# Reordering the first batches' VectorE queue in a cross-attention and mixture-of-experts kernel, with GpSimd's fourth weight split released later

## The chip, the cores and the metric

The kernel runs on one core of a Trainium2 chip, in one launch. The metric is the time of the whole launch in device microseconds; lower is better. Its engines are TensorE (PE in the rows, PEld for its weight loads), VectorE (DVE), ScalarE (ACT), GpSimd (POOL) and SyncE (SP, which only issues transfers). Each takes its instructions strictly in the order in which the program gives them, and waits on semaphores.

## The reference

`x` is (4, 512, 512) and `ctx_1024` is (4, 512, 256). Two residual stages follow one another.

```
q = ctx @ Wq.T + bq ; k = ctx @ Wk.T + bk
attention = softmax(q @ k.T)                       # 512 x 512 for each batch
x = x + layernorm(x) @ attention.T
h = layernorm(x)
logits = h @ gate_w.T ; the two best of 8 experts, their probabilities scaled to sum 1
moe    = sum over the chosen experts of  w * (silu(h @ w_gate) * (h @ w_up)) @ w_down
shared = (silu(h @ sw_gate) * (h @ sw_up)) @ sw_down       # 1408 wide
x = x + moe + shared * sigmoid(h @ shared_gate_w)
```

## The kernel before, in words

The work goes batch by batch (b or t, 0 to 3). Operands of large matmuls are kept as two 16-bit halves, a high one (a cast, made by ScalarE) and a low one (the value less the high one, made by VectorE); a product is three matmuls. The shared feed-forward block of a batch (`ffn_block(t)`) goes over eleven unit tiles j: a gate product, an up product and, two tiles late, a down product. Attention of batch t+1 is threaded into block t by hand-written tables. After the four blocks come 39 blocks of routed experts. Attention of batch 0 and most of that of batch 1 stand ahead of the first block, and all of the change lies there.

What the steps are called below, with their lines in the profile:

- `energy(b, n)` (L1416): one 128-row tile of q @ k.T on TensorE. `row_max(b, n)` (L966): its negated row maximum, VectorE. `exponential(b, n)` (L720): ScalarE.
- `scale_attn(b, n)`: three VectorE instructions, the sum scaled (L973), its reciprocal (L976), and the tile times it (L982).
- `statistics` (L936 and L946) and `variance` with `var_eps` (L949), then `inverse_deviation` on GpSimd (L609), then `normalize(which, b)` (L955), four tiles.
- `turn_x`, `turn_attn`, `turn_h_by_rows` (L1424, L1433, L1460): transposes on TensorE. `x_low`, `attn_low`, `h_low` (L961, L987, L999): low halves on VectorE, from PSUM. `h_high` (L734): the high halves of the first feed-forward rows on ScalarE.
- `project(b, i)` (L1407): q or k. `project(1, 1)` writes the PSUM bank that holds the turned gate weights, so TensorE waits there for the five VectorE steps of the gate split (L1186 to L1195, `gw_step` 5).
- `split_unit_tile(j)` for tiles 0 to 3 on GpSimd: a cast (L602) and a subtraction (L604), both over 128x1536 in SBUF. Tiles 0 and 1 are released by the fourth `attn_ready` of batch 0, that is by `scale_attn(0, 3)`.
- `mix(b, i)` (L1450) and `add_mix` (L993): attention's product and its addition.
- `read_logits` (L1029 and after) and `route`: the router on VectorE. They stand between gate(0) and the first `product(0)` (L1313) of block 0. In TensorE's queue gate(1) goes ahead without that product; up(1) waits for it.

TensorE's order around the change is: `energy(0, 0..3)`, `turn_x(0, 0)`, `turn_x(0, 1)`, `project(1, 0)`, `turn_x(0, 2)`, `turn_x(0, 3)`, the wait for the gate split, `project(1, 1)`, `turn_attn(0, 0..3)`, two energies, `mix(0, 0..3)`, and later `turn_h_by_rows(0)`, `turn_x(1, 2..3)`, gate(0), the router's product, up(0), gate(1), up(1).

Of the kernel before, what the change touches and what calls it, by code (L numbers as in the profile page):

```python
# [103 lines left out]
def build_xattn_moe(nc, x, ctx_in, w_q, b_q, w_k, b_k, gate_w, w_gate, w_up, w_down,  # L104
                    sw_gate, sw_up, sw_down, shared_gate_w, out, xs_dram):
    B, S, H = x.shape
    C = ctx_in.shape[2]
    E, _, I = w_gate.shape
    IS = sw_gate.shape[1]
    D = w_q.shape[0]  # L110
    RT = S // P
    KC = H // P
# [58 lines left out]
    with ExitStack() as stack:  # L171
# [3 lines left out]
        def sem(name):  # L175
            return stack.enter_context(nc.semaphore(name))
# [10 lines left out]
        def att_bank(b, stage, i):  # L187

            if stage == "h":
                return bank[(2, 0, 1, 3)[i]]  # L190
            if four_banks(b, stage):
                return bank[b * 4 + (2 if stage == "qk" else 0) + i]
            return bank[1] if stage == "assign" else bank[i % 2]
# [62 lines left out]
        def place(b):  # L256
            return borrowed_place if b == 1 else own_place
# [110 lines left out]
        normed_ready = [sem("normed_ready1"), sem("normed_ready2")]  # L368
# [10 lines left out]
        hhi_ready, hlo_ready = sem("hhi_ready"), sem("hlo_ready")  # L379
# [42 lines left out]
        def row_tile(b, i):  # L422
            return rows[b][:, i * H:(i + 1) * H]
# [137 lines left out]
        def _(pool):  # L561
# [45 lines left out]
            def inverse_deviation(which, b):  # L607
                pool.wait_ge(var_ready[which], b + 1)
                nc.gpsimd.tensor_tensor(rstd[:, which, :], var_eps[:, which, :], minus_half[:, :],  # L609
                                        ALU.pow).then_inc(rstd_ready[which], 1)  # L610
# [59 lines left out]
            pool.wait_ge(normed_ready[0], RT * 2)  # L670
            split_unit_tile(2)
            inverse_deviation(1, 0)
            pool.wait_ge(normed_ready[1], RT)
            for j in range(3, POOL_TILES):
                split_unit_tile(j)
            inverse_deviation(1, 1)
# [252 lines left out]
        def _(dve):  # L929
            def statistics(which, b):  # L930

                if which == 1:
                    dve.wait_ge(added, RT * b + RT)
                    nc.vector.memset(carrier[:, 1:2], 0.0)
                for i in range(RT):
                    op = nc.vector.bn_stats(stats[:, which, i, :], row_tile(b, i))  # L936
                op.then_inc(stats_done[which], 1)
                variance(which, b)
# [13 lines left out]
            def normalize(which, b):  # L952
                dve.wait_ge(rstd_ready[which], b + 1)
                for i in range(RT):
                    op = nc.vector.tensor_scalar(place(b).normed[:, i, :], row_tile(b, i), mean_var[:, which, i, 0:1],  # L955
                                                 rstd[:, which, i:i + 1], ALU.subtract, ALU.mult)
                    op.then_inc(normed_ready[which], 1)

            def x_low(b, c):
                dve.wait_ge(xhi_ready, KC * b + c + 1)  # L960
                nc.vector.tensor_tensor(place(b).xnT[:, LO, c, :], att_bank(b, "x", c)[:, :],  # L961
                                        place(b).xnT[:, HI, c, :], ALU.subtract).then_inc(xlo_ready, 1)

            def row_max(b, n):
                dve.wait_ge(energy_done, RT * b + n + 1)
                nc.vector.tensor_reduce(neg_max[:, n:n + 1], att_bank(b, "energy", n)[:, :], AX.X, ALU.max,  # L966
                                        negate=True).then_inc(max_ready, 1)

            def inverse_sum(b, n):

                one = slice(n, n + 1)
                dve.wait_ge(exp_done, RT * b + n + 1)
                nc.vector.tensor_scalar(sum_scaled[:, one], exp_sum[:, one], 1.0 / ATT_SCALE, None,  # L973
                                        ALU.mult).then_inc(sum_ready, 1)
                dve.wait_ge(sum_ready, RT * b + n + 1)
                nc.vector.reciprocal(inv_sum[:, one], sum_scaled[:, one]).then_inc(inv_ready, 1)  # L976

            def scale_attn(b, n):

                inverse_sum(b, n)  # L980
                dve.wait_ge(inv_ready, RT * b + n + 1)
                nc.vector.tensor_scalar(place(b).expo[:, n, :], place(b).expo[:, n, :], inv_sum[:, n:n + 1], None,  # L982
                                        ALU.mult).then_inc(attn_ready, 1)
# [13 lines left out]
            def h_low(c):  # L997
                dve.wait_ge(hhi_ready, c + 1)
                nc.vector.tensor_tensor(hT[:, 0, LO, c, :], att_bank(0, "h", c)[:, :],  # L999
                                        hT[:, 0, HI, c, :], ALU.subtract).then_inc(hlo_ready, 1)  # L1000
# [179 lines left out]
            dve.wait_ge(x0_loaded, 16)  # L1180
            statistics(0, 0)

            normalize(0, 0)
            gw_ps = bank[7][:, 0:KC * NL].rearrange("p (k e) -> p k e", k=KC)
            dve.wait_ge(gw_turned, 1)
            nc.vector.tensor_copy(gw3[:, :, 0, :], gw_ps).then_inc(gw_step, 1)  # L1186
# [6 lines left out]
                                    ALU.subtract).then_inc(gw_step, 1)  # L1193
            dve.wait_ge(gw_step, 4)
            nc.vector.tensor_copy(gw3[:, :, 2, :], gw_rest[:, 1, :, :]).then_inc(gw_step, 1)  # L1195
            row_max(0, 0)
            row_max(0, 1)
            scale_attn(0, 0)
            row_max(0, 2)
            scale_attn(0, 1)  # L1200
            row_max(0, 3)
            scale_attn(0, 2)
            x_low(0, 0)
            scale_attn(0, 3)
            for c in range(1, KC):
                x_low(0, c)
            for c in range(KC):
# [18 lines left out]
            row_max(1, 2)  # L1226
            row_max(1, 3)
            normalize(1, 0)
            scale_attn(1, 0)
            for c in range(KC):  # L1230
                h_low(c)
            scale_attn(1, 1)
            scale_attn(1, 2)
            dve.wait_ge(consts_ready, 3)
# [500 lines left out]
```

## Time and profile before

| | |
|---|---|
| median of 3 runs | 689.49 us (689.24 to 690.12) |
| profiled execution, its own time | 687.42 us |
| its span | 685.7 us |
| PE busy | 95% of the span |
| DVE busy | 44% |
| ACT busy | 33% |
| POOL busy | 23% |

The span is the time from the first to the last instruction in the trace. The share of an engine is over the whole span, so it says little of the first 60 us, where the engines take turns. Rows of the timeline read: start in us, length in us, engine, line, operation, what it writes and reads, and how many instructions were merged; in brackets the idle time before it and what ended that.

### The profile page before, as it was taken

To read this page: it belongs to the slowest core of one execution; us is meant where nothing else is said; L and a number is where in the kernel's file an instruction comes from. 1 tells how busy PE (TensorE), PEld (TensorE's weight loads), DVE (VectorE), ACT (ScalarE), POOL (GpSimd) and SP (SyncE) were. 2 spreads that over 40 slices of the span, in tenths; PEclk is the share of its full clock that TensorE was granted. 3 is DMA by queue.
4 is the path that set the end of the run, shared out by engine and by line. 5 is a ranking of instruction groups with operands and counts; after the bars stand their busy time and mean duration, and the time that the engine had idled before them with its cause. 6 is when DMAs were issued, how large, how long until landed. Compare 5 with 4: busy or idle time off the path is not lost.

```text
span 685.7 us, 10319 instructions
## 1 busy us (share of the span) xinstructions
PE 652.5 (95%) x3426; PEld 332.2 (48%) x3426; DVE 300.5 (44%) x703; ACT 228.6 (33%) x341; POOL 161.0 (23%) x134
## 2 busy tenths in 40 slices
PE   8889999999999999999999799999999999999990
PEld 5544444444444444444444344455555555555550
DVE  3899554525524445523559763452222222222220
ACT  3445053313710223620345353332223222223220
POOL 2560280005000004000435700013222222222221
PEclk9999999999999999999999999999999999999995
DMA  9531097222420314430367987348888888888852
GB/s 279 182 92 47 12 307 224 85 93 110 101 39 0 63 32 156 96 60 0 61 210 264 282 276 169 105 117 128 131 128 132 134 129 135 135 126 139 122 72 31
DMA packets 146899, 85.77 MB, mean 125 GB/s; under 512 B 109721, under 2 KB 131481, under 8 KB 146850
## 3 DMA queue, kind: packets, MB, share of 16 engines
q1 hardware_dynamic: 134722, 56.25, 36.0%
q0 software_dynamic: 10544, 27.30, 17.9%
q10 hardware_dynamic: 1584, 1.57, 0.7%
q8 instruction: 31, 0.51, 0.3%
q14 instruction: 18, 0.15, 0.1%
HBM read 32.76 MB, written 27.29 MB: 88 GB/s over the span
## 4 chain that ended last, share of the span: by engine, by line
PE 70%; issue 10%; DMA 7%; DVE 7%; SPq 1%; POOLq 1%; ACT 1%; POOL 1%; ACTq 0%
PE bank L1593 30%; PE bank L1608 16%; PE bank L1641 9%; PE bank L1668 6%; PE bank L1450 5%; DMA out<-staging,token_blk 4%; DMA hidden<-hT 2%; PE bank L1407 2%; DMA arena<-x 1%; PE bank L1416 1%; POOLq L652 1%; DVE arena L955 1%; DVE stats L936 1%; DVE arena L1287 1%; POOL out L657 1%
## 5 line engine op out<-in xcount | busy, mean ns | idle before, releaser
L1593 PE MATMUL bank<-hT,arena 128*128 128x512 f16 x1056 | 238.0, 379 | 5.7 <-DVE prod L1313 4.8
L1593 PEld LDWEIGHTS bank<-hT,arena 128*128 128x128 bf16 x1056 | 102.5, 98 | 132.0 <-DVE prod L1313 6.2
L1641 PE MATMUL bank<-arena,hx_odd 128*128 x936 | 146.0, 313 | 0.0
L1608 PE MATMUL bank<-arena,hidden 128*128 128x512 bf16 x528 | 120.3, 379 | 0.0
L1641 PEld LDWEIGHTS bank<-arena,hx_odd 128*128 128x128 f16 x936 | 91.1, 98 | 53.8 <-issue 0.9
L657 POOL DMA_INDIRECT out<-staging,token_blk x39 | 60.8, 1558 | 165.1 <-ACT staging L913 139.0
L1350 DVE TENSOR_TENSOR prod<-silu_sb,bank 128x352 f32<-128x352 f32 x39 | 20.3, 521 | 150.7 <-PE bank L1641 150.7
L1668 PE MATMUL bank<-arena,hidden 128*128 (+1 forms) x351 | 82.3, 379 | 4.1 <-DMA hidden<-hT 2.5
L1608 PEld LDWEIGHTS bank<-arena,hidden 128*128 128x128 bf16 x528 | 51.3, 98 | 63.0 <-issue 2.3
L875 ACT ACTIVATE silu_sb<-bank 128x512 f32<-128x512 f32 x44 | 26.2, 596 | 112.1 <-PE bank L1593 112.0
L1313 DVE TENSOR_TENSOR prod<-silu_sb,bank 128x512 f32<-128x512 f32 x44 | 30.1, 684 | 75.4 <-PE bank L1593 71.3
L869 ACT CAST hidden<-prod 128x512 bf16<-128x512 f32 x44 | 27.0, 618 | 88.9 <-DVE prod L1313 88.9
L1668 PEld LDWEIGHTS bank<-arena,hidden 128*128 128x128 bf16 (+1 forms) x351 | 34.2, 98 | 41.8 <-issue 7.2
L913 ACT ACTIVATE staging<-bank,w_blk 128x512 f32<-128x512 f32 x39 | 26.8, 687 | 64.6 <-PE bank L1668 64.6
L1318 DVE TENSOR_TENSOR hidden<-prod,hidden 128x512 bf16<-128x512 f32 x44 | 35.0, 799 | 28.7 <-ACT hidden L869 28.5
L609 POOL TENSOR_TENSOR rstd<-var_eps,minus_half 128x4 f32<-128x4 f32 x8 | 9.7, 1207 | 155.7 <-DVE var_eps L949 155.5
L1450 PE MATMUL bank<-arena 128*128 128x512 f16 x192 | 43.1, 379 | 0.0
L901 ACT CAST hT<-prod 128x352 bf16<-128x352 f32 x38 | 18.4, 484 | 63.5 <-DVE prod L1350 63.5
L1287 DVE TENSOR_TENSOR arena<-staging,arena 128x1408 bf16<-128x1408 f32 (+1 forms) x14 | 23.5, 1680 | 15.5 <-ACT arena L845 15.3
L1450 PEld LDWEIGHTS bank<-arena 128*128 128x128 f16 x192 | 18.8, 98 | 23.0 <-issue 0.6
L845 ACT CAST arena<-staging 128x1408 bf16<-128x1408 f32 (+1 forms) x18 | 25.0, 1396 | 9.8 <-DMA staging<-L_ffn_w_gate 7.1
L892 ACT ACTIVATE silu_sb<-bank 128x352 f32<-128x352 f32 x39 | 18.1, 463 | 28.9 <-PE bank L1641 28.9
(190 smaller groups left out, 506.3 us busy)
## 6 DMA issues: line engine op xcount, KB each, us to landing
staging<-L_ffn_w_gate SPq DMA_DIRECT2D x6, 704.0 KB, 4.9
staging<-L_ffn_w_up SPq DMA_DIRECT2D x6, 704.0 KB, 5.9
arena<-x SPq DMA_DIRECT2D x3, 1024.0 KB, 7.4
out<-arena POOLq DMA_DIRECT2D x3, 1024.0 KB, 4.8
staging<-L_ffn_w_down SPq DMA_DIRECT2D x6, 512.0 KB, 3.8
staging<-L_ffn_sw_gate SPq DMA_DIRECT2D x11, 256.0 KB, 3.3
staging<-L_ffn_sw_up SPq DMA_DIRECT2D x11, 256.0 KB, 3.9
staging<-L_ffn_sw_down SPq DMA_DIRECT2D x11, 256.0 KB, 4.5
```

The lines of the kernel that those rows point to most:

```text
L657: nc.gpsimd.indirect_dma_start(out=out[:, :], out_offset=bass.IndirectOffsetOnAxis(ap=token_blk[:, k:k + 1], axis=0), in_=yblk[:, k % 2, : ...
L869: nc.scalar.copy(hidden[:, j % 3, HI, :], prod[:, j % 2, :]).then_inc(hid_hi, 1)
L875: nc.scalar.activation(silu_sb[:, :], gate_ps[:, :], ACT.Silu).then_inc(silu_ready, 1)
L913: nc.scalar.activation(yblk[:, k % 2, :], bank[4 + k % 2][:, :], ACT.Copy, scale=w_blk[:, k:k + 1]).then_inc(y_ready, 1)
L1287: nc.vector.tensor_tensor(arena[:, at + gap:at + gap + n], piece_space[piece_slot(q)][:, 0:n], arena[:, at:at + n], ALU.subtract).then_inc ...
L1313: nc.vector.tensor_tensor(prod[:, j % 2, :], silu_sb[:, :], up_ps[:, :], ALU.mult).then_inc(prod_ready, 1)
L1318: nc.vector.tensor_tensor(hidden[:, j % 3, LO, :], prod[:, j % 2, :], hidden[:, j % 3, HI, :], ALU.subtract).then_inc(hid_lo, 1)
L1450: op = nc.tensor.matmul(att_bank(b, "mix", i)[:, :], place(b).xnT[:, xp, c, i * P:(i + 1) * P], place(b).attnT[:, ap, c, :], start=(c == 0 ...
L1593: op = nc.tensor.matmul(ps[:, :], weights[:, j, wp, kind, c * P:(c + 1) * P], hT[:, t % 2, hp, c, :], start=(c == 0 and s == 0), stop=(c = ...
L1608: op = nc.tensor.matmul(out_ps[i][:, :], hidden[:, j % 3, hp, i * P:(i + 1) * P], weights[:, j, wp, DOWN, :], start=(j == 0 and s == 0), s ...
L1641: op = nc.tensor.matmul(ps[:, 0:I], xT[:, k % X_SLOTS, xp * KC + c, :], arena[:, bass.ds(at + (part_at(0, part) + wp * low_gap(part) + c * ...
L1668: op = nc.tensor.matmul(ps[:, :], hidT[0:n, k % 3, hp, c * P:(c + 1) * P], arena[0:n, bass.ds(at + (DOWN_AT + wp * DN + c * H), H)], start ...
```

## The change

Three edits to the order, none to the arithmetic. In VectorE's queue `row_max(0, 0)` goes ahead of `normalize(0, 0)`, and the maxima, the scalings and `x_low(0, 0)` of batch 0 go ahead of the gate split, which so comes after `scale_attn(0, 3)`. Later in the queue `scale_attn(1, 0)` goes behind the four `h_low`. In GpSimd's queue the split of tile 3 waits for those four `h_low` (`hlo_ready`) in place of the normalized rows (`normed_ready[1]`).

```diff
@@ gpsimd
             split_unit_tile(2)
             inverse_deviation(1, 0)
-            pool.wait_ge(normed_ready[1], RT)
+            pool.wait_ge(hlo_ready, KC)
             for j in range(3, POOL_TILES):
                 split_unit_tile(j)
             inverse_deviation(1, 1)
@@ vector
             statistics(0, 0)
 
+            row_max(0, 0)
             normalize(0, 0)
+            row_max(0, 1)
+            scale_attn(0, 0)
+            row_max(0, 2)
+            scale_attn(0, 1)
+            row_max(0, 3)
+            scale_attn(0, 2)
+            x_low(0, 0)
+            scale_attn(0, 3)
             gw_ps = bank[7][:, 0:KC * NL].rearrange("p (k e) -> p k e", k=KC)
             dve.wait_ge(gw_turned, 1)
             nc.vector.tensor_copy(gw3[:, :, 0, :], gw_ps).then_inc(gw_step, 1)
...
             nc.vector.tensor_copy(gw3[:, :, 2, :], gw_rest[:, 1, :, :]).then_inc(gw_step, 1)
-            row_max(0, 0)
-            row_max(0, 1)
-            scale_attn(0, 0)
-            row_max(0, 2)
-            scale_attn(0, 1)
-            row_max(0, 3)
-            scale_attn(0, 2)
-            x_low(0, 0)
-            scale_attn(0, 3)
             for c in range(1, KC):
                 x_low(0, c)
@@ vector
             normalize(1, 0)
-            scale_attn(1, 0)
             for c in range(KC):
                 h_low(c)
+            scale_attn(1, 0)
             scale_attn(1, 1)
             scale_attn(1, 2)
```

## Rows read from the trace of the kernel before

**Rows 1.** The page, busy time of TensorE: us, share of the span, instructions.
```profile
PE 652.5 (95%) x3426; PEld 332.2 (48%) x3426; DVE 300.5 (44%) x703; ACT 228.6 (33%) x341; POOL 161.0 (23%) x134
```

**Rows 2.** The waits of TensorE, whole span: us in total, times, longest.
```profile
PE bank L1593 <- DVE prod L1313: 4.8, 3, 3.5
```

**Rows 3.** The timeline, 13 to 41 us: attention of batch 0.
```profile
13.44 3.60 PE L1416 MATMUL bank<-arena 128*128 128x512 f32 x8
...
14.92 1.91 DVE L955 TENSOR_SCALAR arena<-arena,mean_var,rstd 128x512 f32<-128x512 f32 x4 [1.17 <-POOL rstd L609]
...
16.75 0.19 DVE L1186 CAST gw<-bank 128x36 bf16<-128x36 f32 x1
...
17.74 1.28 DVE L966 TENSOR_REDUCE neg_max<-bank 128x1 f32<-128x512 f32 x2
...
19.27 0.15 DVE L973 TENSOR_SCALAR sum_scaled<-exp_sum 128x1 f32<-128x1 f32 x1 [0.25 <-ACT arena L720]
...
19.38 1.79 PE L1424 MATMUL bank<-ident,arena 128*128 128x128 f32 x8 [2.34 <-ACT arena L720]
...
23.79 0.49 DVE L982 TENSOR_SCALAR arena<-arena,inv_sum 128x512 f32<-128x512 f32 x1
...
24.35 1.46 POOL L602 CAST arena<-staging 128x1536 bf16<-128x1536 f32 x1 [9.47 <-DVE arena L982]
...
24.56 1.88 PE L1407 MATMUL bank<-arena 128*128 128x512 f32 x4
...
27.67 2.48 DVE L987 TENSOR_TENSOR arena<-bank,arena 128x512 f16<-128x512 f32 x4 [1.45 <-ACT arena L730]
...
29.74 10.52 PE L1450 MATMUL bank<-arena 128*128 128x512 f16 x48
...
30.49 3.10 POOL L604 TENSOR_TENSOR arena<-staging,arena 128x1536 bf16<-128x1536 f32 x1
...
32.98 0.63 DVE L949 TENSOR_SCALAR var_eps<-mean_var 128x4 f32<-128x4 f32 x1
...
40.51 0.67 DVE L993 SCALAR_TENSOR_TENSOR arena<-bank,arena 128x512 f32<-128x512 f32 x1
```

**Rows 4.** The timeline, 45 to 58 us: into the first feed-forward block.
```profile
45.78 1.46 POOL L602 CAST arena<-staging 128x1536 bf16<-128x1536 f32 x1 [2.02 <-DVE arena L955]
...
46.01 1.52 DVE L982 TENSOR_SCALAR hx_odd<-hx_odd,inv_sum 128x512 f32<-128x512 f32 x1
46.14 2.05 ACT L734 CAST hT<-bank 128x512 f16<-128x512 f32 x4 [0.42 <-PE bank L1460]
...
47.33 3.16 POOL L604 TENSOR_TENSOR arena<-staging,arena 128x1536 bf16<-128x1536 f32 x1
47.45 2.47 DVE L999 TENSOR_TENSOR hT<-bank,hT 128x512 f16<-128x512 f32 x4
...
48.27 2.75 PE L1593 MATMUL bank<-hT,arena 128*128 128x512 f16 x12 [0.97 <-DVE hT L999]
...
49.84 0.14 DVE L973 TENSOR_SCALAR sum_scaled<-exp_sum 128x1 f32<-128x1 f32 x1
...
51.96 0.27 DVE L1029 TENSOR_REDUCE logits<-bank 128x36 f32<-128x108 f32 x1 [0.41 <-PE bank L1470]
...
57.24 0.69 DVE L1313 TENSOR_TENSOR prod<-silu_sb,bank 128x512 f32<-128x512 f32 x1
...
57.98 2.76 PE L1593 MATMUL bank<-hT,arena 128*128 128x512 f16 x12 [0.98 <-DVE prod L1313]
```

**Rows 5.** The timeline, 348 to 352 us: a subtraction on either engine.
```profile
348.12 6.13 POOL L641 TENSOR_TENSOR arena<-staging,arena 128x1408 bf16<-128x1408 f32 x2 [5.91 <-ACT arena L845]
...
348.60 2.94 DVE L1318 TENSOR_TENSOR hidden<-prod,hidden 128x512 bf16<-128x512 f32 x1 [6.02 <-ACT hidden L869]
```

**Rows 6.** Windows, TensorE: stretch, its us, busy (count), granted clock, DMA share, GB/s.
```profile
19.60:22.90 3.30, 3.30 (x11) 0.50 1.03 366
23.00:671.00 648.00, 635.07 (x3360) 1.00 0.54 121
```

## The prediction, made before the changed kernel was seen or run

> **What bounds the kernel now.** I began with the page. TensorE is busy 652.5 us of 685.7 [rows 1], so a change of order can act only where TensorE stands idle, or by making it stand idle. The waits of TensorE are next: from the first block on, it waits for VectorE's `product` three times, 4.8 us in all [rows 2], one of them the 0.98 us ahead of up(1) at 57.98 [rows 4]. Behind that point TensorE runs nearly solid, and its whole order is relative to itself. I therefore take it that whatever moves up(1) of block 0 moves the end by as much, and ask only where that matmul goes. The timeline then shows two stretches in which the change works, one per half.
>
> First half, attention of batch 0 [rows 3]: the reader is to see that TensorE ends the energies at 17.04, stands idle 2.34 us for an exponential, resumes at 19.38 and is then dense; its `project(1, 1)` starts at 24.56, and `attn_low` 3.11 us later at 27.67. From there TensorE's `mix` (over at 40.26) and VectorE (its last addition at 40.51) end within 0.25 us of each other, so both set the pace, and a delay of TensorE's passes on in full.
>
> Second half [rows 4]: `h_low` ends at 49.92 and gates the first product; then come two scalings, the router from 51.96 with a wait of 0.41 for TensorE, `product(0)` at 57.24 and up(1) at 57.98. VectorE is the chain there, with no more than that 0.41 of slack.
>
> **What GpSimd does to VectorE in these rows.** This decides the case. The same scaling takes 0.49 us at 23.79, with GpSimd idle, and 1.52 us at 46.01, beside GpSimd's cast from 45.78 to 47.24; it ends at 47.53, 0.29 after that cast [rows 3, 4]. `var_eps`, only 128x4, begins at 32.98 under GpSimd's subtraction (30.49 to 33.59) and ends at 33.61 [rows 3]. A VectorE subtraction with both inputs in SBUF takes 2.94 us beside GpSimd's two [rows 5]. On the other side, low halves read from PSUM keep a pace of 0.60 us under GpSimd (2.47 for four at 47.45), and a scaling of 128x1 at 49.84 takes 0.14 [rows 4]. So while GpSimd works in SBUF, some VectorE instructions stand until the one on GpSimd is over.
>
> **First half, step by step.** The first energy's two matmuls end near 14.47 (the eight start 0.43 apart [rows 3]), about 14.6 as others see them. `row_max(0, 0)` runs 14.6 to 15.3, `normalize` starts at 15.2 in place of 14.92 and ends at 17.11, and `row_max(0, 1)` starts at 17.03. Before, the same series took from 17.74 to 24.28, 6.54 us; without one maximum (0.61) and the wait of 0.25 it takes 5.68 [rows 3]. `scale_attn(0, 3)` so ends at 22.7, 1.6 us sooner. The exponentials are up to 2 us earlier, hidden beside it, and so TensorE's four `turn_x` and `project(1, 0)` are over near 22.
>
> But the gate split, 0.99 us between 16.75 and 17.74 and needed by nobody before 24.56, now starts at 22.7, and the same semaphore releases GpSimd: 0.07 us after the scaling (24.28 to 24.35 [rows 3]) its cast begins, 22.75 to 24.2, then its subtraction to 27.4. Of the five steps the first two read PSUM and pass. The third and fifth are casts from SBUF to SBUF, the fourth a subtraction with both inputs in SBUF. The third comes some 0.36 us after the scaling's end, behind GpSimd's cast. No row shows a cast of 128x36 beside GpSimd. Bounds: none is held (split done at 23.7), only the fourth is (about 24.5, when the cast ends), or all are. The nearest rows are `var_eps`, a small one-input instruction that was held, and the subtraction of rows 5, so I take all. The third then ends at 24.2, the fourth and fifth meet the subtraction, and the split is done at about 27.5. `project(1, 1)` goes from 24.56 to 27.55: +2.99. Should one step slip behind the next cast, of tile 1, it is another 1.46. The three `x_low` come behind the split now, but the first transposes of attention need only 1.7 us of `project(1, 1)` first, which covers them.
>
> The Trainium skill, "SBUF — State Buffer", section "Who interferes with whom", speaks against this change: copies, casts and scalings in a two-port mode, and instructions with two SBUF inputs, block fully against GpSimd. By it all three steps are held, the sum's own +2.99; the rows alone would leave the casts open and allow +0.0. The rows' held scaling and subtraction agree with it.
>
> Tiles 0 and 1 now end before `var_eps` of batch 1, which so loses its 0.46 us of waiting, but TensorE's `mix` is there only 0.25 us behind: -0.2.
>
> **The clock.** TensorE's idle 2.34 us in before was followed by a granted clock of 0.50 (1.2 in place of 2.4 GHz) from 19.6 to 22.9, and 3.3 us of work at half rate is 1.65 us lost [rows 6]. That lies ahead of the wait now, so its going gains nothing. TensorE instead stands idle from 22 to 27.5, the longest idle time of the run. The 3.5 us idle stretch [rows 2] was not followed by a fall [rows 6]. For 5.5 us I take a fall that costs 1.2, bounds 0 and 1.7.
>
> **Second half**, in before's times. `h_high` starts at 46.14, its first ends at 46.73, so `h_low` starts at 46.76 in place of 47.45: gate(0) is 0.69 earlier and `h_low` ends at 49.23. GpSimd starts on tile 3 at 49.29. Its wait delays only its own queue (the next `inverse_deviation` is needed after 81 us) and SP's load of tile 5, used past 88 us: nothing. The scalings now meet it as at 46.01: cast 49.29 to 50.75, `scale_attn(1, 0)` ends at 51.03. `scale_attn(1, 1)` is ready at 51.33, and the subtraction runs 50.83 to 53.99: it ends at 54.27. The third takes its usual 0.78, to 55.05. Before, the four `h_low`, 2.47 us of PSUM reading, lay under that subtraction and covered it; this cover is gone. The router starts at 54.97 in place of 51.96: +3.01 at `product(0)` and up(1). Bounds: nothing held gives -0.69 at gate(0), and at the router the 0.69 too, as it waits for TensorE. TensorE meanwhile is done with gate(1) at 56.3 and idle for 4.7 us: again 0 to 1.7 for the clock, I take 0.7.
>
> **Sum.** 2.99 - 0.2 + 1.2 + 3.01 + 0.7 = +7.7 us. The profiled execution took 687.42 (span 685.7), so 695.1; the median of the runs shown is 2.07 above it, so 689.49 + 7.7 = 697.2.
>
> **Rivals.**
> (a) Only the subtraction of the gate split is held and the casts aren't: `project(1, 1)` stays at 24.6, and the sum is 3.01 - 0.2 + 0.7 and some 0.5 for the clock, +4.0: 693.5. For it: no row of such a cast. Against: `var_eps`.
> (b) One of the two halves does not happen, say because GpSimd's start falls behind VectorE's. Without the second: 2.99 - 0.2 + 1.2 - 0.69 = +3.3, 692.8. Without the first: -0.86 - 0.2 + 3.01 + 0.7 = +2.7, 692.2. Against: the order of starts, 45.78 and 46.01, is a row.
> (c) Faster: GpSimd's work does not hold VectorE in the new places at all. Then the gate split ends at 23.7, `project(1, 1)` gains 0.86 and gate(0) 0.69: -1.55, 687.9. It decides from where both delays together stay under 1.5 us. Against it: the scaling that took 1.52 us is the very instruction that is moved, with the same kind of release.
> (d) The change does nothing: a few tenths each way cancel, 689.5. It needs exactly one small delay of about 1.5 us; nothing in the rows has that size but one cast.
>
> **From this to the numbers.** Forecast 0.72 (a slip behind tile 1's cast included), (a) 0.11, (b) 0.09, (c) 0.05, (d) 0.03. The forecast's own range is 695.3 (no falls of the clock) to 700.7 (both falls, or the slip). I give 692.5 to 700.3, which leaves out (c), (d), half of (b)'s lower case and the worst of the forecast. A measurement of this kernel tells about 0.2%, 1.4 us, from no change. Faster 0.05, within 0.2% 0.04, slower 0.91.
>
> **What would show it.** In the profile after: L1186 near 22.6 and the last gate step (L1195 in the old numbering) near 27.5, that is 4 us or more between them; `project(1, 1)` just behind; a granted clock of 0.50 there; `h_low` 0.7 us closer behind `h_high`; the first two scalings of batch 1 at about 1.5 and 3 us; a wait for `product` ahead of up(1) of some 4.7 in place of 0.98. I am wrong if the gate split takes 1 us, or the scalings 0.5, or if the 3.5 us wait late in the fourth block shrinks by as much as the start is late.

## The result and the profile after

The changed kernel takes 697.87 us (median of 4 runs, 697.55 to 699.36), the kernel before in the same measurement 689.37 (688.66 to 690.12). The ratio is 1.0132, 95% interval 1.0109 to 1.0155, that is 7.5 to 10.7 us slower; the forecast was 697.2. The profiled execution took 697.77 us, its span is 696.0.

First the waits of TensorE in the changed kernel (us in total, times, longest), beside [rows 2]:

```profile
PE bank L1593 <- DVE prod L1313: 8.3, 3, 4.5
PE bank L1407 <- DVE gw L1204: 5.5, 1, 5.5
```

TensorE waits 3.5 us more for `product` than before, and there is a wait that before did not have at all: 5.5 us for the last step of the gate split. The two sums are 9.0 us, but idle time is not yet lost time: TensorE comes to the second wait at 22.24, 2.3 us before `project(1, 1)` starts in before. So the timeline of the first half, beside [rows 3] (the gate split is L1195 to L1204 here):

```profile
13.78 3.60 PE L1416 MATMUL bank<-arena 128*128 128x512 f32 x8
...
14.84 0.69 DVE L966 TENSOR_REDUCE neg_max<-bank 128x1 f32<-128x512 f32 x1 [1.11 <-PE bank L1416]
...
22.39 0.48 DVE L982 TENSOR_SCALAR arena<-arena,inv_sum 128x512 f32<-128x512 f32 x1
...
22.79 0.19 DVE L1195 CAST gw<-bank 128x36 bf16<-128x36 f32 x1
22.94 1.46 POOL L602 CAST arena<-staging 128x1536 bf16<-128x1536 f32 x1 [8.08 <-DVE arena L982]
23.01 0.20 DVE L1197 TENSOR_TENSOR gw_rest<-bank,gw 128x36 f32<-128x36 f32 x1
23.24 1.20 DVE L1199 CAST gw<-gw_rest 128x36 bf16<-128x36 f32 x1
24.48 0.20 DVE L1201 TENSOR_TENSOR gw_rest<-gw_rest,gw 128x36 f32<-128x36 f32 x1
24.48 3.14 POOL L604 TENSOR_TENSOR arena<-staging,arena 128x1536 bf16<-128x1536 f32 x1
24.71 2.96 DVE L1204 CAST gw<-gw_rest 128x36 bf16<-128x36 f32 x1
...
27.72 3.73 PE L1407 MATMUL bank<-arena 128*128 128x512 f32 x4 [5.48 <-DVE gw L1204]
...
32.68 2.48 DVE L987 TENSOR_TENSOR arena<-bank,arena 128x512 f16<-128x512 f32 x4 [3.23 <-ACT arena L730]
```

Five steps over 36 elements take 4.9 us, from 22.79 to 27.67. The third (1.20 in place of 0.18) ends with GpSimd's cast, the fifth (2.96) with its subtraction. The fourth is recorded 6 ns ahead of that subtraction (24.477 against 24.483) and took its 0.20. `project(1, 1)` follows at 27.72 and takes 3.73 us for four matmuls, against 1.88 before.

The second half, beside [rows 4]:

```profile
51.43 2.48 DVE L999 TENSOR_TENSOR hT<-bank,hT 128x512 f16<-128x512 f32 x4 [1.04 <-ACT hT L734]
...
52.27 2.75 PE L1593 MATMUL bank<-hT,arena 128*128 128x512 f16 x12 [0.29 <-DVE hT L999]
...
53.98 1.46 POOL L602 CAST arena<-staging 128x1536 bf16<-128x1536 f32 x1 [5.54 <-DVE hT L999]
...
54.21 1.51 DVE L982 TENSOR_SCALAR hx_odd<-hx_odd,inv_sum 128x512 f32<-128x512 f32 x1
...
55.52 3.15 POOL L604 TENSOR_TENSOR arena<-staging,arena 128x1536 bf16<-128x1536 f32 x1
...
56.02 2.94 DVE L982 TENSOR_SCALAR hx_odd<-hx_odd,inv_sum 128x512 f32<-128x512 f32 x1
...
59.26 0.49 DVE L982 TENSOR_SCALAR hx_odd<-hx_odd,inv_sum 128x512 f32<-128x512 f32 x1
59.66 0.27 DVE L1029 TENSOR_REDUCE logits<-bank 128x36 f32<-128x108 f32 x1
```

The edit to `h_low` does what it says: gate(0) waits 0.29 us in place of 0.97. Then the same three scalings that took 1.52, 0.56 and 0.49 us before take 1.51, 2.94 and 0.49, with no `h_low` beneath GpSimd's subtraction, and the router begins 7.7 us later than before. Last the granted clock, in windows (stretch, its us, TensorE busy, clock, DMA share, GB/s), beside [rows 6]:

```profile
8.00:24.40 16.40, 12.64 (x49) 1.00 0.99 331
24.50:31.20 6.70, 3.48 (x4) 0.50 0.34 98
31.30:65.30 34.00, 28.19 (x173) 1.00 0.25 74
65.50:68.80 3.30, 3.30 (x8) 0.50 0.00 0
68.90:393.00 324.10, 320.30 (x1581) 1.00 0.38 106
393.10:396.40 3.30, 3.30 (x9) 0.50 0.91 279
```

A fall of the clock goes with each of TensorE's three long waits (5.5 us to 27.7, 4.5 to 65.5, 3.5 to 392.2). The first begins inside its wait, at 24.5, and lasts 6.7 us, the other two 3.3. The fall of before, at 19.6, is gone.

The delay of the same instruction of TensorE against before, read from the two traces, adds up so:

| TensorE's instruction | start before | start after | step |
|---|---|---|---|
| `project(1, 1)` | 24.56 | 27.72 | +3.16: gate split held |
| `turn_attn(0, 0)` | 26.28 | 31.28 | +1.84: clock at 0.50 |
| `turn_h_by_rows(0)` | 44.40 | 49.07 | -0.33: `var_eps` no longer held |
| gate(0) | 48.27 | 52.27 | -0.67: `h_low` first |
| up(1) | 57.98 | 65.50 | +3.52: scalings held (3.70), less 0.18 in the router |
| eight matmuls later | 59.72 | 68.85 | +1.61: clock at 0.50 |

That is +9.13 by the seventieth microsecond. It is carried on unchanged: the wait in the fourth block ends at 383.08 in before and at 392.22 here, 9.14 later, and lasts 3.5 us in both. Behind it 1.70 more are lost, where this execution had a fall and the profiled one of before had none. That fits the difference of 10.35 us between the spans of the profiled executions, where the medians differ by 8.5. The steps hold for this pair of executions; a second pair is compared below, at the control.

### The profile page after: what moved, and what is told of

It is laid out like the page before. It is cut to its first block, busy times and chain, and to the rows that moved or that the text cites. A ratio compares the mean times of both kernels' runs of the same rounds, so it can differ in the third digit from the quotient of the medians.

```text
span 696.0 us, 10319 instructions
## 1 busy us (share of the span) xinstructions
PE 657.4 (94%) x3426; PEld 333.5 (48%) x3426; DVE 306.3 (44%) x703; ACT 228.9 (33%) x341; POOL 161.0 (23%) x134
## 4 chain that ended last, share of the span: by engine, by line
PE 81%; DVE 6%; DMA 6%; SPq 2%; issue 2%; ACT 1%; POOL 0%; POOLq 0%; ACTq 0%
PE bank L1593 30%; PE bank L1608 16%; PE bank L1641 15%; PE bank L1668 9%; PE bank L1450 6%; DMA hidden<-hT 3%; PE bank L1407 2%; DMA out<-staging,token_blk 2%; PE bank L1416 1%; SPq L531 1%; DVE arena L1287 1%; DMA arena<-L_xattn_Wk 1%; DVE hx_odd L982 1%; DVE neg_max L966 1%; SPq L530 1%
## 5 line engine op out<-in xcount | busy, mean ns | idle before, releaser
L1593 PE MATMUL bank<-hT,arena 128*128 128x512 f16 x1056 | 241.3, 383 | 8.6 <-DVE prod L1313 8.3
```

Of the source, the lines that this page charges most:

```text
L1593: op = nc.tensor.matmul(ps[:, :], weights[:, j, wp, kind, c * P:(c + 1) * P], hT[:, t % 2, hp, c, :], start=(c == 0 and s == 0), stop=(c = ...
```

## The experiments

Every kernel is compared with the kernel before on its own chip, whose median was 687.9 us beside the first four, 687.5 beside the next four and 687.4 beside the last three. Times of one kernel spread over some 4 us there, in second_half over 6.2, so the ratios carry the verdicts, and the timelines the causes.

| kernel | median us | ratio to before (95%) |
|---|---|---|
| first_half | 691.86 | 1.0048 (1.0031 to 1.0065) |
| second_half | 691.57 | 1.0070 (1.0045 to 1.0095) |
| gate_free | 692.12 | 1.0060 (1.0034 to 1.0085) |
| both_free | 688.55 | 1.0006 (0.9988 to 1.0024) |
| fill_two | 695.06 | 1.0121 (1.0096 to 1.0146) |
| h_low_old_release | 688.06 | 1.0013 (1.0000 to 1.0026) |
| before_fill | 687.28 | 1.0005 (0.9992 to 1.0019) |
| both_free_fill | 686.47 | 0.9994 (0.9979 to 1.0009) |
| after_again | 696.19 | 1.0135 (1.0115 to 1.0154) |
| before_again | 686.78 | 0.9989 (0.9974 to 1.0003) |
| fill_all | 693.26 | 1.0073 (1.0056 to 1.0089) |

**Each half alone.** `first_half` is the diff without its edits to `h_low` and to GpSimd, `second_half` has only those.

> The kernel before with the first half of the change alone: maxima, scalings and x_low(0, 0) of batch 0 ahead of the gate split; the later part of both queues as before. Theory (GpSimd's split of tile 0 holds the gate split, and TensorE's long idle time brings a fall of its clock): project(1, 1) at about 27.7, a granted clock of 0.50 behind it, the split of tile 3 as before; +3.2 for the wait, +1.8 for the clock, -0.3 for var_eps: +4.7 us, 694.1. Rival (the clock's fall is not tied to the idle time): +2.9, 692.3. Rival (the halves only cost together): within 1 us of before.

> The kernel before with the second half of the change alone: the four h_low ahead of scale_attn(1, 0), GpSimd's tile 3 released by them. Theory: gate(0) 0.7 us earlier, the first two scalings of batch 1 at 1.5 and 2.9 us, up(1) of the first block 2.8 us later, then a fall of the clock of about 1.6: +4.4 us, 693.8. Rival (no fall of the clock without the fall in the first half): +2.8, 692.2. With first_half the two should sum to the change's +8.5 to within 1 us.

Both halves cost: 3.3 us (2.1 to 4.5) and 4.8 us (3.1 to 6.5) by the ratios, together 8.1 where the whole is 9.1 by its ratio. The second is as expected. The first is not: the expected +4.7 lies outside its interval, and the rival's +2.9 inside. But the rival's ground, no fall tied to the idle time, is not in the profile: the clock is at 0.50 from 25.9 to 32.5, and up(1) starts at 62.89, 4.91 late. That execution was the slowest of the four (692.57 us), and the other three have no trace. The timeline of first_half has the same held gate split, and tile 3 as before:

```profile
22.43 1.20 DVE L1199 CAST gw<-gw_rest 128x36 bf16<-128x36 f32 x1
23.67 0.20 DVE L1201 TENSOR_TENSOR gw_rest<-gw_rest,gw 128x36 f32<-128x36 f32 x1
23.90 2.96 DVE L1204 CAST gw<-gw_rest 128x36 bf16<-128x36 f32 x1
...
52.35 2.47 DVE L999 TENSOR_TENSOR hT<-bank,hT 128x512 f16<-128x512 f32 x4
...
55.12 0.56 DVE L982 TENSOR_SCALAR hx_odd<-hx_odd,inv_sum 128x512 f32<-128x512 f32 x1
```

In second_half the router starts 10.58 us behind the first transpose of `turn_h_by_rows` (43.40 to 53.98), before 7.56: +3.02, where the prediction had 3.01. Its clock falls once ahead of 380 us, from 59.8 to 63.1, right behind up(1), with no fall in the first half, so the rival that tied the two falls together is out.

**Is it GpSimd, or the order itself?** In `gate_free` only GpSimd's release of tile 0 changes. In `both_free` tile 3 moves too.

```diff
             pool.wait_ge(attn_ready, RT)
+            pool.wait_ge(gw_step, 5)               # gate_free and both_free
             split_unit_tile(0)
...
-            pool.wait_ge(hlo_ready, KC)
+            pool.wait_ge(prod_ready, PRIME + 1)    # both_free
             for j in range(3, POOL_TILES):
```

> The changed kernel, but GpSimd's split of tile 0 waits for the fifth step of the gate split besides attn_ready. Theory (the hold by GpSimd): the gate split takes about 1.1 us again and ends near 23.9, project(1, 1) starts just behind it, no fall of the clock before 30 us; GpSimd's tiles 0 and 1 end about 1 us later than in the changed kernel, near 33.5, and hold var_eps of batch 1 again for up to 1 us. The first half is then worth -0.3 against before and the second half keeps its +4.4: 693.5. Rival (moving the gate split behind the scalings costs by VectorE's own time): 697 to 698, as the changed kernel.

> As gate_free, and GpSimd's split of tile 3 is released by the first product of block 0 (behind the router) instead of the four h_low. Theory: all three scalings of batch 1 at 0.49 us, the router as soon as TensorE has its logits, up(1) 0.5 to 0.7 us earlier than in the kernel before, in relation to the start of the block; tile 3 now meets the low half of the rows (L1015 in the old numbering) once, which has slack: 688.4, about -1.0 us against before. Rival (tile 3's split only moves its cost on to the next SBUF instructions): 690 to 692.

The timeline of gate_free, VectorE's order being that of the changed kernel:

```profile
21.92 0.19 DVE L1196 CAST gw<-bank 128x36 bf16<-128x36 f32 x1
22.15 0.20 DVE L1198 TENSOR_TENSOR gw_rest<-bank,gw 128x36 f32<-128x36 f32 x1
22.38 0.18 DVE L1200 CAST gw<-gw_rest 128x36 bf16<-128x36 f32 x1
22.60 0.20 DVE L1202 TENSOR_TENSOR gw_rest<-gw_rest,gw 128x36 f32<-128x36 f32 x1
22.83 0.18 DVE L1205 CAST gw<-gw_rest 128x36 bf16<-128x36 f32 x1
...
31.60 0.81 DVE L950 TENSOR_SCALAR var_eps<-mean_var 128x4 f32<-128x4 f32 x1
...
50.15 2.94 DVE L983 TENSOR_SCALAR hx_odd<-hx_odd,inv_sum 128x512 f32<-128x512 f32 x1
```

The same five steps in the same place take 1.1 us once GpSimd is held back, so their cost was GpSimd's and not the order's. The time is 1.0060, the second half's share: the first half is then worth nothing. What it could have gained stands at `var_eps`, which takes 0.81 us in place of 0.17, held by tile 1's subtraction.

In both_free all scalings are free as well:

```profile
50.01 0.49 DVE L983 TENSOR_SCALAR hx_odd<-hx_odd,inv_sum 128x512 f32<-128x512 f32 x1
...
50.80 0.49 DVE L983 TENSOR_SCALAR hx_odd<-hx_odd,inv_sum 128x512 f32<-128x512 f32 x1
...
51.58 0.49 DVE L983 TENSOR_SCALAR hx_odd<-hx_odd,inv_sum 128x512 f32<-128x512 f32 x1
...
57.88 2.76 PE L1594 MATMUL bank<-hT,arena 128*128 128x512 f16 x12 [1.08 <-DVE prod L1314]
```

From the first transpose of h (44.88) to up(1) are 13.00 us where before has 13.58: the gain of 0.5 to 0.7 that was expected is there. Tile 3 meets the fourth scaling (1.51 us at 58.12) and the low half of the rows (2.80 in place of 2.29) instead, which have slack. Still the whole is not faster than before: the interval, -0.8 to +1.7 us, leaves the expected -1.0 out. Its rows show where the gain went in this execution. The clock fell from 24.0 to 27.3, behind a wait of 1.69 us, and from `project(1, 1)` to `turn_attn` are 3.25 us where gate_free has 1.82. At 382 it fell again, for 6.7 us.

**`h_low` ahead, GpSimd as before.** Of the second half only VectorE's edit:

```diff
             normalize(1, 0)
-            scale_attn(1, 0)
             for c in range(KC):
                 h_low(c)
+            scale_attn(1, 0)
```

> The kernel before with only the four h_low ahead of scale_attn(1, 0); GpSimd's tile 3 is released by the normalized rows as before. Theory: gate(0) 0.7 us earlier, the h_low lie under tile 3's cast and subtraction, scale_attn(1, 0) waits some 0.9 us for the end of the subtraction, the other two are not held; the router starts 0.3 us later, up(1) is within 0.3 us of before and the time within 0.2%: 688. Rival (the move of h_low costs by itself, whatever GpSimd does): +3, 691.

`h_low` (45.92 to 48.40) lies under tile 3 (cast from 44.94, subtraction 46.48 to 49.59), and the first scaling waits for the rest of it:

```profile
48.70 1.18 DVE L982 TENSOR_SCALAR hx_odd<-hx_odd,inv_sum 128x512 f32<-128x512 f32 x1
...
50.17 0.49 DVE L982 TENSOR_SCALAR hx_odd<-hx_odd,inv_sum 128x512 f32<-128x512 f32 x1
...
57.18 2.76 PE L1593 MATMUL bank<-hT,arena 128*128 128x512 f16 x12 [1.69 <-DVE prod L1313]
```

Up(1) is 13.62 us behind the first transpose of h, before 13.58. The ratio, 1.0013 (1.0000 to 1.0026), is as expected and far from the rival's +3. So moving `h_low` costs nothing to speak of and gains nothing; the cost of the second half comes with GpSimd's new release, which puts tile 3 beside the scalings. It is the place that counts and not the lateness: released later still, in both_free, tile 3 held none of the three. The new release without the move of `h_low` was not run.

**The clock.** Transposes of the identity whose result nothing reads are put into TensorE's waits. The waits stay.

```diff
             turn_x(0, 3)
+            for _ in range(46):                        # fill_two, fill_all; 12 in both_free_fill
+                nc.tensor.transpose(bank[4][:, 0:P], ident[:, :], ident[:, :])
             pe.wait_ge(gw_step, 5)
...
                     attention(t, j, "gate")
+                    for _ in range(FILL.get((t, j), 0)):   # {(0, 1): 38} in fill_two, (3, 3): 28 as well
+                        nc.tensor.transpose(bank[1][:, 0:P], ident[:, :], ident[:, :])  # in fill_all
                     pe.wait_ge(prod_ready, t * UT + PRIME + j)
```

> The changed kernel with the two new idle times of TensorE filled with work that nothing reads: 46 transposes of the identity ahead of the wait for the gate split (109 ns each, 5.0 of 5.5 us) and 38 ahead of up(1) of block 0 (4.1 of 4.5 us). All waits of the change stay. Theory (the two falls of the granted clock come of the idle times and cost what the rows behind the waits show, 1.84 and 1.62 us): clock at 1.00 from the start to 380 us, project(1, 1) and up(1) at the same distance behind what releases them, 3.5 us less than the changed kernel: +5.0 against before, 693 where before is 688. Rival (the slower matmuls there have another cause, or TensorE's speed is covered by VectorE): +8.5, 696.5.

> fill_two and 28 filling transposes in the wait for up(3) of the fourth block as well, so that TensorE stands idle in none of the three waits; the waits themselves stay. Theory: the changed kernel less 3.5 us for the two falls and less up to 1.7 for the third: 4 us under after_again, +3.5 to +4.5 against before. Rival (the falls cost nothing in the time of the whole): within 1 us of after_again.

> The changed kernel once more, beside the two below on the same chip. Theory: +8.5 us against before within the interval of the first measurement; the granted clock falls behind the wait for the gate split and behind the wait for up(1). Rival: on another chip or day the falls are absent and it is +5 to +6.

> The kernel before as a kernel of its own: a control with a profile. Ratio 1.000, interval within 0.2%. Theory on the clock: a fall near 383 us behind the 3.5 us wait in most executions; the execution profiled before the change had none, which would explain that its own time was 2 us under the median of the runs beside it. Rival: no fall there, as in that execution.

The windows of fill_two, then of fill_all, over all of the work behind the first 8 us:

```profile
8.00:389.90 381.90, 373.03 (x1877) 1.00 0.39 113
390.10:393.40 3.30, 3.30 (x10) 0.50 0.93 297
```

```profile
8.00:679.00 671.00, 655.62 (x3466) 1.00 0.56 125
```

The falls go with the idle times. In fill_two `project(1, 1)` starts at 27.61, 0.11 ahead of the changed kernel's, and `turn_attn` at 29.43, 1.85 ahead; up(1) is at 63.63, 1.87 ahead, and has no slow matmuls behind it: 3.5 us by then, as expected. In the time of the whole the expectation failed: fill_two is 8.3 us (6.6 to 10.0) slower than before, where +5.0 was expected and the rival said +8.5, and its ratio of 1.0121 does not stand apart from 1.0132. That of fill_all does: on one chip 693.26 against 696.19 for after_again, 2.9 us, where about 4 were expected, and the intervals 1.0056 to 1.0089 and 1.0115 to 1.0154 are apart. Its +5.0 us (3.8 to 6.1) against before agrees with what the waits alone put on up(1): 7.52 - 1.84 = 5.7.

The rows tell where the rest went. TensorE's first down product of the experts starts at 463.66 in fill_all and at 467.72 in after_again: the 4 us are all there. From that product to the end the one takes 228.7 us and the other 226.1. In all thirteen profiles this part lasts between 226.1 and 229.2, with 1.5 to 4.9 us in which TensorE waits for transposed rows (fill_two 4.2, fill_all 4.0, after_again 1.9, after 2.5), and neither goes by whether a kernel is filled. So by the rows the falls of the clock cost what was expected up to the experts; in the time of the whole 2.9 us are shown, for the three falls together, and whether the rest is the experts' scatter is not shown.

The control before_again shows the fall near 383 that was expected of it, from 382.7 to 386.0, and another from 44.8 to 48.1; none at 19.6. The idle times of the kernel before end in a fall in one execution and not in the next.

This matters for the table of steps above. The profiled execution of before had the fall at 19.6, and it starts `project(1, 1)` at 24.56, where before_again starts it at 22.39. So before_again and after_again, the pair profiled later, give other steps and a sum that is 0.6 smaller:

| TensorE's instruction | before_again | after_again | difference | in the first pair |
|---|---|---|---|---|
| `project(1, 1)` | 22.39 | 27.03 | +4.64 | +3.16 |
| `turn_attn(0, 0)` | 24.11 | 30.29 | +6.18 | +5.00 |
| `turn_h_by_rows(0)` | 43.30 | 48.08 | +4.78 | +4.67 |
| up(1) | 57.43 | 64.50 | +7.07 | +7.52 |
| eight matmuls later | 59.16 | 67.70 | +8.54 | +9.13 |

In this pair `var_eps` gives back 1.4 us and not 0.33, since it is held for 1.69 us in before_again, and before_again loses 0.55 us to its own fall at 44.8 (14.13 us from the first transpose of h to up(1), where before has 13.58). The two falls of after_again cost 1.54 and 1.47 us.

**Can it be made faster?** The fillers were also put into the kernel before, and into both_free (12 ahead of the wait for the gate split), in both with 28 ahead of up(3) of the fourth block. The edit of before_fill:

```diff
                 energy(0, n)
+            for _ in range(18):
+                nc.tensor.transpose(bank[6][:, 0:P], ident[:, :], ident[:, :])
             turn_x(0, 0)
...
                     attention(t, j, "gate")
+                    for _ in range(FILL.get((t, j), 0)):   # {(3, 3): 28}
+                        nc.tensor.transpose(bank[1][:, 0:P], ident[:, :], ident[:, :])
```

> The kernel before with filling transposes in its own idle times: 18 ahead of turn_x(0, 0) (2.0 of 2.3 us) and 28 ahead of up(3) of the fourth block (3.1 of 3.5 us). Theory (idle times of that length bring a fall of the clock in a part of the executions): no fall at 19.6 and none near 385; the first gives up to 1.0 us, of which VectorE's wait for GpSimd at var_eps takes most back, the second 1.7 us in the executions that had it, so -1 to -2.5 us and a narrower spread of times than before's 4 us. Rival: no difference, 688.

> both_free with 12 filling transposes ahead of the wait for the gate split and 28 ahead of up(3) of the fourth block. Theory: none of the falls at 24 and 382 us that the profile of both_free showed, up(1) 0.2 to 0.7 us ahead of before_fill's: 685 to 686 where before is 688, and at or below before_fill. Rival (the falls in both_free cost nothing in the end): 688.

Neither beats before: 1.0005 and 0.9994. The gains that were expected, -1 to -2.5 us and -2 to -3, lie outside the intervals. The order of the two is as expected: up(1) starts at 57.49 in before_fill and at 56.16 in both_free_fill, and the medians are 0.8 us apart the same way. The waits of TensorE show where a part of the gain went. First before_fill, then both_free_fill:

```profile
PE bank L1673 <- DMA hidden<-hT: 3.7, 3, 2.2
PE bank L1461 <- DVE arena L956: 2.6, 1, 2.6
```

```profile
PE bank L1674 <- DMA hidden<-hT: 2.3, 1, 2.3
```

TensorE's first down product of the experts, at 458 us, waits 2.2 and 2.3 us for the transposed rows, in before 1.0. In before_fill the clock fell at 44.5, behind the 2.6 us wait for `normalize`, in both_free_fill at 458.9, behind this one. Ahead of the rows' own transfer SyncE issues a transposed load (`hx_odd<-xs_dram`), and that issue takes 2.37 and 2.47 us in these two kernels, from 452.39 and 451.55, where the eleven other profiles have 1.28 to 1.31. This is 1.1 to 1.2 us, nearly all of what they wait longer. Why the issue is long in the two executions that come to it earliest stays open.

## Why the prediction was right, point by point

**The cause.** Right, and shown from both sides: the holds appear where GpSimd's release and VectorE's instruction meet (first_half, second_half), and go when only GpSimd's release is moved (gate_free, both_free).

**First half.** The delay of `project(1, 1)` was put at +2.99 and measured +3.16. That it came so near is partly luck: the row it was counted from, 24.56, belongs to an execution with a fall of the clock just ahead, and in the pair profiled later the delay is 4.64. The sum does not depend on it, since `var_eps` gives the difference back. `scale_attn(0, 3)` ends at 22.87 instead of 22.7, since the energies of this execution began 0.34 later (13.78 against 13.44). The choice among three bounds, all steps held, was nearly right: both casts were, which no row of before had shown; the fourth step was not. It began at 24.48, with the cast just over and 6 ns ahead of the subtraction. The Trainium skill, "SBUF — State Buffer", section "Who interferes with whom", says that whichever issues first has the ports for its whole length and the other blocks fully; the trace agrees, with 0.20 us for the fourth step and 2.96 for the fifth. The slip behind tile 1's cast did not happen. `var_eps` gave back 0.33, where 0.2 was said.

**Second half.** The scalings were forecast to end at 51.03, 54.27 and 55.05 and the router to start 3.01 later; second_half measured 3.02. At up(1) it was 2.84. The router's chain is 0.18 shorter there, a term that the prediction left out: in before ScalarE was loading an activation table until 52.96, and the router's exponential, ready at 52.74, started at 52.97; in the changed kernel the load was over at 57.05 and the exponential started at 60.48, 0.03 behind its input.

**The clock.** The mechanism was right and the size off: 1.2 and 0.7 were taken, the rows show 1.84 and 1.61. The second lies within the bounds of 0 and 1.7, the first 0.14 past them. The upper bound took a fall to last 3.3 us, as in [rows 6]; this one lasted 6.7, and all of `project(1, 1)` went at the lower clock. In first_half, where the clock stayed low for 5.6 us behind the wait, it cost 2.9: the two energies behind `turn_attn` start 5.25 late and `project(1, 1)` 2.35. The third fall, near 392, was not in the sum. It did not move the comparison by its full size, since before has it in one of its two profiled executions.

**The total.** 9.13 us by row, 7.7 forecast, 8.5 between medians: the clock terms were too small by 1.55, and the other terms nearly cancel (+0.17, -0.13, -0.16). The 0.6 between rows and medians is a difference between executions, as the pair profiled later is 8.54 apart. So the total came nearer than its clock terms deserved. What the forecast rested on, that a delay of up(1) reaches the end in full, holds in the rows as far as the experts. The upper end of the forecast's own range, 700.7, does not come out of its terms: both falls at their bound of 1.7 give 698.7, the slip behind tile 1's cast alone 698.7, and both together 700.2. Rival (a) fell with the two held casts, (b) with first_half and second_half, which both cost, and (c) and (d) with the ratio.

## What to carry to other kernels

Before an instruction of VectorE is moved, lay GpSimd's timeline beside its new place: a cast or scaling from SBUF to SBUF cost there what was left of GpSimd's instruction, 3 us for 36 elements here, while low halves read from PSUM kept their 0.60 us each, and a scaling of 128x1 its 0.14 us. So try PSUM-reading work beneath GpSimd's long instructions, and count the semaphore that releases GpSimd as part of the order: `h_low` moved alone was free, moved with the release it cost 4.8 us. A new wait of TensorE of several us can cost a fall of its clock on top, 1.5 to 2.9 us each in the rows. And profile the kernel before more than once: its two executions differ by 2.2 us at the instruction from which the first term was counted.

## What the runs showed of the hardware that was not expected

A held VectorE instruction gets in between two GpSimd instructions that follow at once. In the changed kernel GpSimd's subtraction ends at 27.62 and the fifth gate step at 27.66, although tile 1's cast is recorded from 27.57. In [rows 5] VectorE's subtraction ends at 351.54, although GpSimd's second one is recorded from 350.94; that one takes 3.32 us and the first 2.87. So in these rows a held instruction pays for one GpSimd instruction, not for the whole series.

An earlier chain can be absorbed by such a hold. In before_again, with no fall of the clock at 19.6, VectorE reaches `var_eps` at 30.82 and stands for 1.69 us:

```profile
29.39 3.10 POOL L604 TENSOR_TENSOR arena<-staging,arena 128x1536 bf16<-128x1536 f32 x1
...
30.82 1.69 DVE L949 TENSOR_SCALAR var_eps<-mean_var 128x4 f32<-128x4 f32 x1
```

In before it stood 0.46 us longer than it needs, behind the slower clock [rows 3]. GpSimd's second subtraction, and not the clock, sets the pace there: of the 2.17 us by which `project(1, 1)` starts earlier in before_again than in before, 1.10 are left at `turn_h_by_rows(0)`. Filling TensorE's idle time, in before_fill, gave no more (43.38, against 43.30 in before_again).

Whether a wait of 1.7 to 3.5 us is followed by a fall differs between executions and kernels: 1.69 us in both_free was, 1.70 us in the same place of gate_free was not, and the 3.5 us wait near 383 to 392 was followed by one in each of the nine profiles of other runs that have it, but not in the first profile of before.
